# First attention of a vision-transformer layer: scores and values on 64x64 parts of the array instead of block-diagonal copies

**Profile.** The page is one execution under the profiler, slowest core; times in us unless marked ns, Lnnn a source line. Parts: engine busy times, 40 slices in busy tenths (PEclk is TensorE's granted clock), DMA queues, the critical chain, the costliest instruction groups (busy, mean ns, idle before and its releaser), DMA issues.

```text
span 358.7 us, 9631 instructions
## 1 busy us (share of the span) xinstructions
PE 265.0 (74%) x3837; PEld 223.4 (62%) x3837; DVE 293.0 (82%) x655; ACT 196.9 (55%) x402; POOL 141.2 (39%) x184
## 2 busy tenths in 40 slices
PE   0753878787977859786878768986978578587586
PEld 0442566585877649775777667775967477565353
DVE  6679867679889997999799979998999787667533
ACT  3554354864973766466655757475747645543220
POOL 5306313444446064515442544254405440742101
PEclk9988699999998998999898989898999696999698
DMA  7961001001000001000100010000000000000000
GB/s 243 405 116 46 0 3 47 0 2 46 3 2 3 2 3 57 2 3 0 55 0 0 0 55 0 0 0 13 3 2 3 11 2 2 13 0 6 11 0 13
DMA packets 4887, 10.46 MB, mean 29 GB/s; under 512 B 1205, under 2 KB 2325, under 8 KB 4853
## 3 DMA queue, kind: packets, MB, share of 16 engines
q1 hardware_dynamic: 4852, 10.00, 8.8%
HBM read 9.21 MB, written 0.79 MB: 28 GB/s over the span
## 4 chain that ended last, share of the span: by engine, by line
DVE 49%; PE 20%; issue 13%; ACT 7%; POOL 5%; DMA 4%; SPq 2%; DVEq 0%; ACTq 0%; POOLq 0%
DVE mkd_hi L812 6%; DMA w_f<-in_w_ff 4%; DVE mvd_lo L745 3%; DVE xn L693 3%; DVE xr L875 3%; PE a_psum L1024 2%; PE a_psum L993 2%; PE a_psum L986 2%; DVE kd_lo L732 2%; DVE s_lo L677 2%; PE a_psum L988 2%; PE a_psum L987 2%; DVE e L831 2%; DVE mrow_max L826 2%; DVE k_lo L679 2%
## 5 line engine op out<-in xcount | busy, mean ns | idle before, releaser
L327 POOL TENSOR_TENSOR ve<-mv,eps_c 128x1 f32<-128x1 f32 x32 | 6.2, 193 | 108.2 <-DVE mv L688 108.2
L370 POOL TENSOR_TENSOR mkd_lo<-mqk_lo,head_mask 96x768 f16<-96x768 f16 x16 | 27.1, 1712 | 39.6 <-DVE mqk_lo L679 39.6
L812 DVE TENSOR_TENSOR mkd_hi<-mqk_hi,head_mask 96x768 f16<-96x768 f16 x16 | 30.8, 1964 | 0.0
L1024 PE MATMUL a_psum<-h1s_hi,wqkv_hi 128*128 128x128 f16 x96 | 22.9, 239 | 6.6 <-DVE q_lo L679 3.6
L342 POOL TENSOR_TENSOR p<-e,row_inv 128x768 f32<-128x768 f32 x8 | 12.8, 1595 | 28.8 <-DVE row_inv L767 28.8
L993 PE MATMUL b_psum<-wp_hi 128*128 128x384 f16 x85 | 23.9, 380 | 0.0
L1024 PE MATMUL a_psum<-h1s_rest,wqkv_lo 128*128 128x128 f16 x96 | 23.1, 240 | 0.0
L1024 PE MATMUL a_psum<-h1s_rest,wqkv_hi 128*128 128x128 f16 x96 | 23.0, 240 | 0.0
L1024 PE MATMUL a_psum<-h1s_lo,wqkv_hi 128*128 128x128 f16 x96 | 22.9, 239 | 0.0
L1024 PE MATMUL a_psum<-h1s_hi,wqkv_lo 128*128 128x128 f16 x96 | 22.8, 238 | 0.0
L986 PE MATMUL a_psum<-wp_hi,x_hi 128*128 128x192 f16 x48 | 15.3, 320 | 8.9 <-DVE wp_lo L663 8.4
(11 more groups left out here) (249 smaller groups left out, 1327.7 us busy)
## 6 DMA issues: line engine op xcount, KB each, us to landing
x_f<-in_x SPq DMA_DIRECT2D x8, 384.0 KB, 3.0
wqkv_f<-in_w_qkv SPq DMA_DIRECT2D x3, 768.0 KB, 8.5
w_f<-in_w_ff SPq DMA_DIRECT2D x1, 768.0 KB, 10.9
out_h<-res SPq DMA_DIRECT2D x8, 96.0 KB, 1.6
wp_f<-in_w_patch SPq DMA_DIRECT2D x1, 576.0 KB, 4.6
wo_f<-in_w_out SPq DMA_DIRECT2D x1, 576.0 KB, 9.9
w_f<-in_w_ff SPq DMA_DIRECT2D x1, 576.0 KB, 13.5
rows_b<-in_row_vectors SPq DMA_DIRECT2D x1, 486.0 KB, 7.1
```

What stands on the lines that cost most here:

```text
L370: last = nc.gpsimd.tensor_tensor(keep(mkd_lo[:, half]), repeated(mqk_lo, half), head_mask[:, :, :, :], ALU.mult)
L812: last = nc.vector.tensor_tensor(keep(mkd_hi[:, half]), repeated(mqk_hi, half), head_mask[:, :, :, :], ALU.mult)
L1024: last = nc.tensor.matmul(ps, left, right, start=(n == 0), stop=(n == len(steps) - 1))
```

**Timings so far.**

| what | before |
|---|---|
| time, median of 3 runs (lowest to highest) | 360.07 us (359.94 to 360.4) |
| profiled execution: span of its core | 358.7 us (its own device time is not listed apart from the three above) |
| VectorE busy | 293.0 us (82%), 655 instructions |
| TensorE matmul busy | 265.0 us (74%), 3837 instructions |
| ScalarE busy | 196.9 us (55%), 402 instructions |
| GpSimd busy | 141.2 us (39%), 184 instructions |
| chain that ended last, by engine | VectorE 49%, TensorE 20%, issue 13%, ScalarE 7%, GpSimd 5% |
| key copies kd on VectorE (high, low) | 5.8 us in 16, 9.5 us in 16 |
| low value copies vd on VectorE | 8.0 us in 32 |
| high value copies vd on ScalarE | 16.5 us in 32 |

**Reference program.**

```python
t = xp @ w_patch + b_patch                       # (16, 64, 192)
h = layernorm(t, g1, beta1)
q, k, v = jnp.split(h @ w_qkv, 3, axis=-1)       # 12 heads of 64
q, k, v = map(split_heads, (q, k, v))            # (16, 12, 64, 64)
dots = jnp.einsum('bhid,bhjd->bhij', q, k) * DH ** (-0.5)
attn = jax.nn.softmax(dots, axis=-1)
o = jnp.einsum('bhij,bhjd->bhid', attn, v)
t = o.transpose(0, 2, 1, 3).reshape(b, -1, INNER) @ w_out + b_out + t
...  # MLP, second attention, quantised layer
```

**Modification.** The block-diagonal tiles, their zeroing, their copies and their semaphores go. Each head is multiplied by itself on a 64x64 part of the array: the scores take 72 matmuls of 64 columns per tile instead of 36 of 128, the attended values take 36 per half instead of 18, of 64 columns each. So that the values of the two heads of a pair lie in different partitions, they are computed by 20 matmuls of 64 stationary columns per tile instead of 10 of 128, all with 384 moving columns. The loops over the middle cycles are written out on every engine. The scores lie in PSUM by head of the pair, and the softmax's views follow.

```diff
-        v_hi, v_lo = hi_lo("v", [P, PAIRS, P])
-        kd_hi, kd_lo = hi_lo("kd", [P, TILE_IMAGES, PAIRS, 2, TOKENS])
-        vd_hi, vd_lo = hi_lo("vd", [P, TILE_IMAGES, PAIRS, 2, DH])
+        v_hi, v_lo = hi_lo("v", [P, TILE_IMAGES, PAIRS, DH])
...
-            nc.gpsimd.memset(kd_hi.ap().bitcast(F32), 0.0).then_inc(blocks_zeroed, 1)
             x_split(*first)
-            nc.gpsimd.memset(kd_lo.ap().bitcast(F32), 0.0).then_inc(blocks_zeroed, 1)
-            for blocks in (vd_hi, vd_lo):
-                nc.gpsimd.memset(blocks.ap().bitcast(F32), 0.0).then_inc(blocks_zeroed, 1)
...  # and so on every engine:
-            with pool.Fori(1, TILES - 4) as t:
+            for t in range(1, TILES - 4):
...  # ScalarE's list
                 if b1: exp2(*b1)
-                if a1: v_blocks(*a1)
...  # VectorE's list
                 if a1: k_split(*a1)
                 if b1: s_split(*b1, 0)
-                if a1: k_blocks(*a1)
                 if a2: h2_split(*a2)
                 if b2: c_split(*b2)
                 if b1: s_split(*b1, 1)
                 if a1: v_split(*a1)
                 if b2: projected(*b2)
-                if a1: v_blocks(*a1)
                 if b2: quantise(*b2)
...  # VectorE, the first tile
             k_split(*first)
-            dve.wait_ge(blocks_zeroed, 2)
-            k_blocks(*first)
             blocks_lo(5, w1_lo[:, :, :], w1_f[:, :, :], w1_hi[:, :, :])
             v_split(*first)
             weight_lo(6, w2_lo[:, :, :], w2_f[:, :, :], w2_hi[:, :, :])
             shift1(*first)
-            dve.wait_ge(blocks_zeroed, 10)
-            v_blocks(*first)
+            dve.wait_ge(blocks_zeroed, 6)
             softmax1(*first)
...  # TensorE: values
-                for j in range(2):
-                    cols = slice(HB * P * j, HB * P * (j + 1))
-                    last = over_blocks(bank(a1_psum, j, HB * P), wqkv_hi[:, :, 2, :], wqkv_lo[:, :, 2, :], cols, h1_hi, h1_lo, h1_rest, True)
+                def of_head(w, block, hd):
+                    return w[:, block, 2, :].rearrange("p (a h d) -> p a h d", h=2, d=DH)[:, :, hd, :]
+                steps = ((h1_hi, wqkv_hi, 0), (h1_hi, wqkv_lo, 0), (h1_lo, wqkv_hi, 0), (h1_rest, wqkv_hi, 1), (h1_rest, wqkv_lo, 1))
+                for i in range(TILE_IMAGES):
+                    for n, (act_part, w, block) in enumerate(steps):
+                        for hd in range(2):
+                            last = nc.tensor.matmul(a1_psum[hd * TOKENS:(hd + 1) * TOKENS, i, 0:HB * P], act_part[:, i * TOKENS:(i + 1) * TOKENS],
+                                                    of_head(w, block, hd), start=(n == 0), stop=(n == len(steps) - 1))
...  # TensorE: scores
-                pe.wait_ge(S["kd_ready"], done)
+                pe.wait_ge(S["k_lo_ready"], done)
                 pe.wait_ge(S["v_lo_ready"], done)
                 for a in range(PAIRS):
-                    for i in range(TILE_IMAGES):
-                        toks = slice(i * TOKENS, (i + 1) * TOKENS)
-                        ps = a1_psum[toks, a // HB, (a % HB) * P:(a % HB + 1) * P]
-                        last = product(ps, q_hi[:, a, toks], q_lo[:, a, toks], kd_hi[:, i, a, :, :].rearrange("p h m -> p (h m)"),
-                                       kd_lo[:, i, a, :, :].rearrange("p h m -> p (h m)"))
+                    for n, (left, right) in enumerate(((q_hi, k_hi), (q_hi, k_lo), (q_lo, k_hi))):
+                        for i in range(TILE_IMAGES):
+                            for hd in range(2):
+                                toks, rows = slice(i * TOKENS, (i + 1) * TOKENS), slice(hd * DH, (hd + 1) * DH)
+                                last = nc.tensor.matmul(a1_psum[toks, hd, a * TOKENS:(a + 1) * TOKENS], left[rows, a, toks], right[rows, a, toks],
+                                                        start=(n == 0), stop=(n == 2))
...  # TensorE: attend
-                        last = product(ps, vd_hi[:, i, a, :, :].rearrange("p h d -> p (h d)"),
-                                       vd_lo[:, i, a, :, :].rearrange("p h d -> p (h d)"), pt_hi[:, a, toks], pt_lo[:, a, toks])
+                        for n, (left, right) in enumerate(((v_hi, pt_hi), (v_hi, pt_lo), (v_lo, pt_hi))):
+                            for hd in range(2):
+                                rows = slice(hd * TOKENS, (hd + 1) * TOKENS)
+                                last = nc.tensor.matmul(a2_psum[rows, j, (a % HB) * P + i * TOKENS:(a % HB) * P + (i + 1) * TOKENS],
+                                                        left[rows, i, a, :], right[rows, a, toks], start=(n == 0), stop=(n == 2))
```

More of the change, by code:

```diff
@@ L198, in vit_layer @@
         names = ("x_loaded x_hi_ready x_lo_ready patch_done t1_ready t1_stats_ready t1_moments_ready ve1_ready rs1_ready t1_b_ready "
-                 "k_done v_done k_hi_ready k_lo_ready v_hi_ready v_lo_ready xn1_ready tr1_done h1_ready h1_hi_ready h1_lo_ready kd_ready vd_ready vd_hi_ready scores_done row_max_ready "
+                 "k_done v_done k_hi_ready k_lo_ready v_hi_ready v_lo_ready xn1_ready tr1_done h1_ready h1_hi_ready h1_lo_ready scores_done row_max_ready "
                  "shifted_ready exp_ready row_sum_ready row_inv_ready p1_ready out_done t2_ready t2_stats_ready "
@@ L236, in two, with by_image_flat @@
             return v.rearrange("p (b a) c -> p b (a c)", b=2)
+        def by_image_flat(v):
+            return v[:, :, :, :].rearrange("p i a d -> p i (a d)")
         mixed, remixed = (psum[:, :, :].rearrange("p b w -> p (b w)").rearrange("p (c w) -> p c w", w=CHUNK_STEP)[:, :, 0:MIXW2]
@@ L243, in vit_layer @@
         a1_both = a1_psum[:, :, 0:HB * P]
-        scores1 = a1_both.rearrange("p b (h m) -> p b h m", m=TOKENS)
-        e1_banks = e1[:, :, :].rearrange("p (b h) m -> p b h m", b=2)
+        scores1 = a1_both.rearrange("p b (a m) -> p b a m", m=TOKENS)
+        e1_banks = e1[:, :, :].rearrange("p (b a) m -> p b a m", b=2)
         def keep(v):
@@ L297, in _ @@
                 load_x(t, t)
-            with sp.Fori(0, TILES - 4) as t:
+            for t in range(0, TILES - 4):
                 load_x(t + 4, t + 4)
@@ L341, in softmax1 @@
                 freed(pool, S["pt_done"][1], prev)
-                nc.gpsimd.tensor_tensor(p1[:, :, :], e1[:, :, :], row_inv[:, :].unsqueeze(2).to_broadcast([P, HEADS, TOKENS]),
+                inv = row_inv[:, :].rearrange("p (b a) -> p b a", b=2).unsqueeze(3)
+                nc.gpsimd.tensor_tensor(p1[:, :, :].rearrange("p (a b) m -> p b a m", b=2), e1_banks, inv.to_broadcast([P, 2, PAIRS, TOKENS]),
                                         ALU.mult).then_inc(S["p1_ready"], 1)
@@ L495, in k_split @@
             def k_split(t, done, prev):
-                hi_part(S["k_done"], a1_both, S["kd_ready"], S["k_hi_ready"], two(k_hi[:, :, :]), done, prev, WEIGHT_DOWN)
+                hi_part(S["k_done"], a1_both, S["scores_done"], S["k_hi_ready"], two(k_hi[:, :, :]), done, prev, WEIGHT_DOWN)
             def v_split(t, done, prev):
-                hi_part(S["v_done"], a1_both, S["vd_ready"], S["v_hi_ready"], two(v_hi[:, :, :]), done, prev, WEIGHT_DOWN)
+                hi_part(S["v_done"], a1_both, S["o_done"][1], S["v_hi_ready"], by_image_flat(v_hi), done, prev, WEIGHT_DOWN)
             def by_image(hi_ready, hi, blocks, width, free, ready, done, prev):
@@ L509, in by_image @@
                 last.then_inc(ready, 1)
-            def v_blocks(t, done, prev):
-                by_image(S["v_hi_ready"], v_hi, vd_hi[:, :, :, :, :].rearrange("p i a h d -> p i a (h d)"), DH, S["o_done"][1],
-                         S["vd_hi_ready"], done, prev)
             def mv_blocks(t, done, prev):
@@ L631, in _ @@
             weight_hi(8, mp_hi[:, :, :], mp_f[:, :, :])
-            act.wait_ge(blocks_zeroed, 10)
+            act.wait_ge(blocks_zeroed, 6)
             exp1(*first)
-            v_blocks(*first)
             cycle(step_args(2), step_args(1), first, None, None)
@@ L637, in _ @@
             cycle(step_args(4), step_args(3), step_args(2), step_args(1), first)
-            with act.Fori(1, TILES - 4) as t:
+            for t in range(1, TILES - 4):
                 cycle(*(step_args(t + n) for n in (4, 3, 2, 1, 0)))
@@ L724, in k_split @@
                 lo_part(S["k_hi_ready"], S["k_lo_ready"], two(k_lo[:, :, :]), a1_both, two(k_hi[:, :, :]), done, WEIGHT_DOWN)
[L726 to L734, removed]
             def v_split(t, done, prev):
-                lo_part(S["v_hi_ready"], S["v_lo_ready"], two(v_lo[:, :, :]), a1_both, two(v_hi[:, :, :]), done, WEIGHT_DOWN)
+                lo_part(S["v_hi_ready"], S["v_lo_ready"], by_image_flat(v_lo), a1_both, by_image_flat(v_hi), done, WEIGHT_DOWN)
             def by_image(blocks, dense, width, free, ready, done, prev):
@@ L747, in by_image @@
                 last.then_inc(ready, 1)
-            def v_blocks(t, done, prev):
-                dve.wait_ge(S["v_lo_ready"], done)
```

(13 more changed lines are left out.)

**Predicted.** The prediction took VectorE to bound the kernel where the change acts. It summed 6.3 us from seven cycles, 4.3 us at the start and 0.4 us from written-out loops to 11.0 us, giving 349.0 us, range 344 to 356.

**After the run.** Run time went down by 2.9%.

| | before | after |
|---|---|---|
| time, median (lowest to highest) | 360.24 us (359.94 to 363.72, 4 runs) | 350.76 us (348.44 to 352.86, 4 runs) |
| ratio to before, 95% interval | 1 | 0.9712 (0.9652 to 0.9773) |
| profiled execution: time, span | span 358.7 us | 351.57 us, span 349.8 us |

A forecast was written before the change was run, and what follows sets the result against it.

The forecast's parts named there:

- Only 0.65 us per cycle is sure: Middle cycles, VectorE: without key copies, the values' low part no longer starts 0.65 us after ScalarE's high part ends.
- 0.9 us with shifts: Gain counted in each of seven cycles: the sure 0.65 us plus some more where later contended operations shift.
- 6.3 us were counted: Gain forecast for the cycles together: 0.9 us in each of seven.
- The start, 4.3 us: First tile: without key copies, the values' low part need not wait from 30.19 to 34.50 us; 4.3 us come free.
- the feared 1.8 us per cycle: TensorE, keys to values: if the values' halves don't run together, 1.8 us more per cycle, about 364 us; slower 0.07.
- the 0.4 us counted: Gain counted for writing out the loops over the middle cycles, put at a few tenths of a microsecond.

**Why the prediction was right in the time, and only partly in its reasons.**

**The main cause.** The kernel gained mainly because VectorE's rounding for the quantised layer stopped running beside a GpSimd instruction, the low part of the MLP's hidden layer. Before, the rounding started 0.13 us behind it and took 1.64 us; with the key copies gone it starts 0.45 us ahead and takes 0.26 us. The chain: without the copies VectorE makes the low part of the values 0.03 us behind ScalarE's high part instead of 0.65 us, and the whole row of VectorE's work behind it comes earlier against the MLP's work on the other engines. The proof is that the kernel before, with its loops written out and all copies kept, took 348.22 us when GpSimd's instruction had only to wait for the rounding, against 350.76 us for the changed kernel; with the loops written out alone it took 358.59 us. And a fill of 0.64 us in front of the values' low part, which takes the lead away, put the changed kernel at 359.7 us (355.05 to 366.0); with the same fill and the wait on GpSimd it took 348.81 us.

**The size.** Of the 8.9 us of span, the start gave 4.4 us, the next three cycles lost 2.7, the four after them gave 12.2 and the end lost 5.1. Between the row maxima of the fourth and the eighth tile the four cycles took 147.3 us before and 135.1 us after, 3.06 us less each. 1.64 us of that is the stretch from the values' low part to the row maxima (5.56 to 3.92 us), where the rounding lies. Another 1.33 us on average is the stretch from the row maxima to the next low part of the keys. Most of that is the next patch embedding: its eighteen steps took 2.6 to 2.7 us in all four cycles before, at the lower clock (0.50 to 0.53), and 1.4 us in three of the four after, at full clock (1.00); in the first they took 2.72 us after too. TensorE had been idle for 3.20 to 3.29 us ahead of them before and for 1.92 to 2.00 us after, so the idle time went with the clock but did not settle it. In the kernel before with only the wait on GpSimd and its loops written out, all four ran at full clock behind 1.73 to 2.10 us. Over the traces of both kernels and of six variants the four cycles took 134.9 to 135.9 us with no such overlap, 137.1 us with one, 143.8 us with three, 147.2 and 147.3 us with four, whatever copies they had.

**"Only 0.65 us per cycle is sure", 0.9 us with shifts: the mis-sized term.** The prediction took 0.65 us as what VectorE no longer keeps the values' low part waiting, and put 0.25 us on later contended operations that it did not name. The wait at the values was read rightly: in the cycles in which TensorE computed the values at full clock, the stretch from the keys' low part to the values' low part went from 4.31 to 3.72 us. In other cycles the lower clock fell on the values and the stretch took up to 5.30 us. What was missed is that this small lead decides which of two instructions starts first. The profile before had it: two 0.26 us roundings stood there as 1.64 and 0.53 us, in the same cycle as a GpSimd instruction of 1.65 us with nearly the same start. The four cycles gained 12.2 us. The three before them lost 2.7 us (91.1 to 93.8 us), for which no run gives a cause, so the seven cycles gave 9.5 us where 6.3 us were counted.

**The start, 4.3 us.** The prediction took as free the time by which the first tile's key copies held up the values' low part. The first row maxima came 4.4 us earlier (37.8 to 33.4 us), but that is no fixed price of the copies. With the first tile's key copies put back into the changed kernel they came at 32.9 us and the kernel took 348.73 us. In five traces with the first tile's key copies they came between 32.9 and 37.8 us, in three without between 33.4 and 33.8 us. The copy that took 3.99 us before ran beside GpSimd's set-up, and put back it took 0.41 us; without copies another instruction met GpSimd there and took 3.10 instead of 1.34 us. And of the lead only 1.7 us was left at the fourth tile.

**What the sum left out.** From the row maxima of the last tile to the end the changed kernel's trace took 87.6 us against 82.5 us, 5.1 us given back. Part of it is the main cause again. In the first of the last cycles the second half of the rounding met the same GpSimd instruction in the changed kernel and took 1.57 us, where it took 0.26 us before:

```profile
292.34 0.26 DVE L852 TENSOR_SCALAR xr<-xn 128x192 f32<-128x192 f32 x1
292.46 1.64 POOL L359 TENSOR_TENSOR gls_lo<-gl,gls_hi 128x768 f16<-128x768 f32 x1 [0.26 <-ACT gls_hi L483]
292.64 1.57 DVE L855 TENSOR_SCALAR xc<-xr 128x192 f32<-128x192 f32 x1
```

The second softmax's sum (mrow_sum) then started 4.65 us after the rounding instead of 3.53, 1.1 us of the 5.1. Of the six variants only the changed kernel with its first key copies put back has this too. Another 1.7 us stands on two sets of the six fillers that keep TensorE busy in the last cycle, 2.03 and 1.92 us against 1.08 and 1.14 us before (the last set, 1.20 against 1.92 us, won nothing back: the kernels end 2.46 and 2.43 us after it starts). Over all traces the stretch took 82.5 to 87.6 us. Why the clock falls there in one execution and not in another stays open, so the rest isn't put down to the change.

**The rivals.** The values' halves do run together: two matmuls of 384 columns start every 0.17 us at full clock, so the feared 1.8 us per cycle did not come. The written-out loops alone gave a ratio of 0.9963 (0.9906 to 1.0019), which no effect and the 0.4 us counted both fit. Nor did the smaller matmuls make the gain: the kernel before with the wait on GpSimd gained as much without them.

So the time (349.0 forecast, 350.76 measured) agreed partly by luck: the cycles gave 9.5 us instead of 6.3, for a reason that the prediction did not name, and that stood against 5.1 us lost at the end, which it did not count.

**What to carry to other kernels.**

Where one instruction takes several times as long in some cycles as its shape takes elsewhere in the same profile (1.64 against 0.26 us here), look at what runs on GpSimd at that moment before counting anything removed as gain. A change that moves one engine by half a microsecond can be worth several times that, either way; try the order directly, with one wait, before rewriting the work (with the loops written out, the wait gave 348.22 us instead of 358.59). And a copy of 0.3 us on the busiest engine costs nothing where that engine waits right behind it, as in the traced execution with the copies put back (348.49 us).

**What the runs showed of the hardware.**

- VectorE's rounding from SBUF to SBUF in float32 (128x192) does not slow down beside a GpSimd instruction, it waits: started 0.13 us behind one, it ended 0.12 us behind its end, after 1.64 us; started 0.19 us behind (with the fill), it ended 0.12 us behind too, after 1.58 us; started ahead, it took 0.26 us. The Trainium skill, "SBUF — State Buffer", section SBUF: two separate sides, calls the port pair that the two engines share an exclusive lock, held for the whole instruction by whichever starts first; the trace agrees, with 0.13 us behind and 0.45 us ahead as the two cases.
- Four matmuls of 64 columns on 64x64 parts started every 0.03 us, where two of 128 columns on 128x64 parts had started every 0.06 us: a tile's scores took about 0.6 instead of 1.0 us, with twice the instructions.
- One kernel's executions could lie 12 us apart (348.49 to 360.44 us in ten, with the copies put back), where the eight executions of the two kernels with GpSimd's wait lay within 2.6 us (346.76 to 349.27).
